# First attention's output projection with the weights stationary and 512 queries moving

### What does this kernel compute?

```python
q = jnp.einsum('btc,hcd->bhtd', x, Wq)      # k and v alike
scores = jnp.einsum('bhtd,bhsd->bhts', q, k) * scale + bias[None]
scores = jnp.where(causal[None, None], scores, jnp.float32(-jnp.inf))
w = jax.nn.softmax(scores, axis=-1)
out = jnp.einsum('bhts,bhsd->bhtd', w, v)
out = jnp.transpose(out, (0, 2, 1, 3)).reshape(x.shape[0], Tq, H * D)
return out @ Wp + bp                         # out: 512 x 1024 per sequence, Wp: 1024 x 128
```

### Which lines change?

The output projection is turned round. The weights are the stationary operand, and the 512 queries of a tile move; the product comes out channels by queries, in three fp32r products (high by high, low by high, high by low). A sequence is done in two parts of four pairs, the first in step 5 of its own sequence and the second in step 1 of the next one. ScalarE copies the result to `YT`, TensorE turns it back by four transposes in the following step, and VectorE adds all 512 tokens to `x` at once. The tile from `po` is now split in two: ScalarE writes the high part, VectorE the low part. The weights are split once, by VectorE, at the start.

```diff
-            RING = PAIRS + 4
+            PART = PAIRS // 2
+            RING = PART + 2
...
-                        def out_project(b, k):
-
-                            for q in range(PAIRS):
-                                s = (b * PAIRS + q) % RING
-                                y = nc.tensor.matmul(pm[:, 0:C], OT[:, s, k * P:(k + 1) * P], wp_sb[:, q, :],
-                                                     start=(q == 0), stop=(q == PAIRS - 1))
+                        def out_project(c):
+
+                            pe.wait_ge(ot_ok, PART * (c + 1))
+                            if c == 0:
+                                pe.wait_ge(wp_ok, 2)
+                            for p in range(PART * c, PART * c + PART):
+                                q, at = p % PAIRS, p % RING
+                                nc.tensor.matmul(pm[:], wph[:, q, :], OTh[:, at, :], start=(p % PART == 0), stop=False)
+                                nc.tensor.matmul(pm[:], wpl[:, q, :], OTh[:, at, :], start=False, stop=False)
+                                y = nc.tensor.matmul(pm[:], wph[:, q, :], OTl[:, at, :], start=False, stop=(p % PART == PART - 1))
                             y.then_inc(y_ok, 1)
+
+                        def turn_back(c, bank):
+
+                            pe.wait_ge(yt_ok, c + 1)
+                            for j in range(QT):
+                                z = nc.tensor.transpose(bank[:, j * P:(j + 1) * P], YT[:, j * P:(j + 1) * P], ident[:])
+                            z.then_inc(z_ok, 1)
...
-                            if closing(n):
+                            if projected(n) is not None:
                                 pe.wait_ge(vc_ok, units(n))
-                                out_project(n // PAIRS - 1, n % PAIRS - 1)
+                                out_project(projected(n))
+                            if projected(n - 1) is not None:
+                                pe.wait_ge(vc_ok, units(n))
+                                turn_back(projected(n - 1), pm)
...
-                        for k in range(QT):
-                            pe.wait_ge(x_ok, QT * (B - 1) + k)
-                            out_project(B - 1, k)
+                        out_project(2 * B - 1)
+                        turn_back(2 * B - 1, po)
...
+                        def take_high(n):
+                            act.wait_ge(mix_ok, n + 1)
+                            nc.scalar.activation(OTh[:, n % RING, :], po[:], ACT.Copy).then_inc(oth_ok, 1)
+
+                        def back(c):
+                            act.wait_ge(y_ok, c + 1)
+                            nc.scalar.activation(YT[:], pm[:], ACT.Copy).then_inc(yt_ok, 1)
...
                         def take(n):
-                            dve.wait_ge(mix_ok, n + 1)
-                            nc.vector.tensor_copy(OT[:, n % RING, :], po[:]).then_inc(ot_ok, 1)
-
-                        def add(b, k):
-                            dve.wait_ge(y_ok, QT * b + k + 1)
-                            r = x[:, b * QT + k, :]
-                            nc.vector.tensor_tensor(r, r, pm[:, 0:C], ALU.add).then_inc(x_ok, 1)
+                            dve.wait_ge(oth_ok, n + 1)
+                            nc.vector.tensor_tensor(OTl[:, n % RING, :], po[:], OTh[:, n % RING, :].bitcast(F),
+                                                    ALU.subtract).then_inc(ot_ok, 1)
+
+                        def add(c, bank):
+                            dve.wait_ge(z_ok, c + 1)
+                            if c % 2 == 1:
+                                dve.wait_ge(x_ok, c)
+                            r = x[:, c // 2 * QT:c // 2 * QT + QT, :]
+                            nc.vector.tensor_tensor(r, r, bank[:].rearrange("p (j c) -> p j c", c=C), ALU.add).then_inc(x_ok, 1)
```

More of the change, by code:

```diff
@@ L734, in wide_attention @@
                 PT = two("PT", [P, WIDTH])
-                OT = sbuf(ctx, f"{tag}OT", [P, RING, S])
+                OTh = sbuf(ctx, f"{tag}OTh", [P, RING, S], FR)
+                OTl = sbuf(ctx, f"{tag}OTl", [P, RING, S], FR)
+                wph = sbuf(ctx, f"{tag}wph", [P, PAIRS, C], FR)
+                wpl = sbuf(ctx, f"{tag}wpl", [P, PAIRS, C], FR)
+                YT = sbuf(ctx, f"{tag}YT", [P, S])
                 tick = sbuf(ctx, f"{tag}tick", [1, 8])
@@ L740, in wide_attention @@
                 names = ("proj_ok", "hi_ok", "lo_ok", "s_ok", "max_ok", "exp_ok", "inv_ok", "norm_ok", "t_ok", "ta_ok", "td_ok",
-                         "v_ok", "vc_ok", "mix_ok", "ot_ok", "y_ok", "x_ok")
+                         "v_ok", "vc_ok", "mix_ok", "oth_ok", "ot_ok", "wp_ok", "y_ok", "yt_ok", "z_ok", "x_ok")
                 (proj_ok, hi_ok, lo_ok, s_ok, max_ok, exp_ok, inv_ok, norm_ok, t_ok, ta_ok, td_ok,
-                 v_ok, vc_ok, mix_ok, ot_ok, y_ok, x_ok) = sems(ctx, tag, *names)
+                 v_ok, vc_ok, mix_ok, oth_ok, ot_ok, wp_ok, y_ok, yt_ok, z_ok, x_ok) = sems(ctx, tag, *names)
                 def bank_of(i, a):
@@ L768, in outs, with copied, projected @@
                     b, k = n // PAIRS, n % PAIRS
-                    return max(0, QT * (b - 1) + min(k, QT)) if b else 0
-                def closing(n):
-                    return n >= PAIRS and 1 <= n % PAIRS <= QT
+                    return (n + 2) // PAIRS + max(0, (n - 2) // PAIRS)
+                def copied(n):
+                    return (n + 3) // PAIRS + max(0, (n - 1) // PAIRS)
+                def projected(n):
+                    if n % PAIRS == PART + 1:
+                        return n // PAIRS * 2
+                    if n % PAIRS == 1 and n > PAIRS:
+                        return n // PAIRS * 2 - 1
+                    return None
                 with nc.Block() as block:
@@ L860, in _ @@
                                     pe.wait_ge(x_ok, outs(n - 1))
+                                if copied(n - 1):
+                                    pe.wait_ge(yt_ok, copied(n - 1))
                                 project(n + 1, 0)
@@ L945, in _ @@
                             m, run = n - 1, n < STEPS
+                            if m >= 1:
+                                take_high(m - 1)
                             if n + 1 < STEPS:
@@ L963, in _ @@
                                 exponential(n, 2, 1)
+                            if projected(n) is not None:
+                                back(projected(n))
+                            if run:
                                 exponential(n, 0, 1)
                                 exponential(n, 1, 1)
+                        take_high(STEPS - 1)
+                        back(2 * B - 1)
                     @block.vector
@@ L997, in take @@
                         def take(n):
-                            dve.wait_ge(mix_ok, n + 1)
-                            nc.vector.tensor_copy(OT[:, n % RING, :], po[:]).then_inc(ot_ok, 1)
-                        def add(b, k):
-                            dve.wait_ge(y_ok, QT * b + k + 1)
-                            r = x[:, b * QT + k, :]
-                            nc.vector.tensor_tensor(r, r, pm[:, 0:C], ALU.add).then_inc(x_ok, 1)
+                            dve.wait_ge(oth_ok, n + 1)
[7 more added lines that the diff above has]
+                            nc.vector.tensor_tensor(r, r, bank[:].rearrange("p (j c) -> p j c", c=C), ALU.add).then_inc(x_ok, 1)
                         low(0, 0)
                         low(0, 1)
+                        nc.vector.tensor_copy(wph[:], wp_sb[:]).then_inc(wp_ok, 1)
+                        dve.wait_ge(wp_ok, 1)
+                        nc.vector.tensor_tensor(wpl[:], wp_sb[:], wph[:].bitcast(F), ALU.subtract).then_inc(wp_ok, 1)
                         for n in range(STEPS + 1):
@@ L1036, in _ @@
                                 maximum(n, 0, 1)
-                            if closing(n):
-                                add(n // PAIRS - 1, n % PAIRS - 1)
+                            if projected(n - 1) is not None:
+                                add(projected(n - 1), pm)
                             if run:
@@ L1041, in _ @@
                         take(STEPS - 1)
-                        for k in range(QT):
-                            add(B - 1, k)
+                        add(2 * B - 1, po)
         def narrow_constants(ctx, tag, scale, w_kqv, b_dup, v_bias, p_full, p_bias, pick, slope, route_on):
```

### What did one profiled run look like?

How to read it: one execution, slowest core, us unless ns; L and a number is a source line. 1 busy time by engine, 2 the same in 40 slices (tenths; PEclk the granted TensorE clock), 3 DMA queues, 4 the chain that set the end, 5 groups by cost and what they waited for, 6 DMA issues and landing times. The chain is left out here.

```text
span 1758.0 us, 31967 instructions
## 1 busy us (share of the span) xinstructions
PE 1481.0 (84%) x10794; PEld 1108.5 (63%) x10794; DVE 1204.5 (69%) x4788; ACT 1071.2 (61%) x2593; POOL 792.2 (45%) x1104
## 2 busy tenths in 40 slices
PE   6869999999999999987740994799999999981795
PEld 5746677676767676756630894466666666651795
DVE  6648777777777777647651573688999999971452
ACT  5757667766676767634420341588888888870341
POOL 3435555555544555431545355111444454235365
PEclk9979999999999999998965897699999999995898
DMA  3900000000000000000102453000000000001352
GB/s 117 231 4 1 1 2 1 1 1 1 1 1 1 2 1 1 1 1 26 58 29 54 100 108 50 20 1 7 14 8 19 20 13 5 11 11 44 94 110 29
DMA packets 75938, 52.89 MB, mean 30 GB/s; under 512 B 6712, under 2 KB 69946, under 8 KB 75776
## 3 DMA queue, kind: packets, MB, share of 16 engines
q1 hardware_dynamic: 58784, 39.44, 8.0%
q0 software_dynamic: 15616, 10.23, 4.1%
q10 hardware_dynamic: 1376, 1.18, 0.2%
HBM read 28.25 MB, written 26.26 MB: 31 GB/s over the span
## 5 line engine op out<-in xcount | busy, mean ns | idle before, releaser
L783 POOL TENSOR_TENSOR a0prob<-a0prob,a0inv 128x512 f32<-128x512 f32 (+3 forms) x512 | 349.8, 720 | 325.0 <-DVE a0inv L989 325.0
L933 ACT ACTIVATE a0prob<-a0prob,a0nm 128x512 f32<-128x512 f32 (+3 forms) x512 | 281.7, 554 | 35.2 <-DVE a0nm L982 35.0
L1478 ACT ACTIVATE a1prob<-a1prob,a1nm 128x384 f32<-128x384 f32 (+3 forms) x512 | 252.2, 553 | 7.0 <-DVE a1nm L1585 5.7
L1585 DVE CUSTOM_DVE_ANT_0 a1prob<-a1ps,a1bias 128x256 f32<-128x256 f32 (+3 forms) x512 | 228.6, 485 | 14.5 <-issue 14.3
L982 DVE CUSTOM_DVE_ANT_0 a0prob<-a0ps,a0bias 128x512 f32<-128x512 f32 (+3 forms) x512 | 231.2, 482 | 1.2 <-issue 1.2
L1304 PE MATMUL a1pt<-ident,a1prob 128*128 128x128 f32 x1280 | 197.9, 285 | 31.4 <-DVE a1PT L1594 21.0
L1304 PEld LDWEIGHTS a1pt<-ident,a1prob 128*128 128x128 f32 x1280 | 145.6, 144 | 73.1 <-DVE a1PT L1594 37.2
L827 PE MATMUL a0pt<-ident,a0prob 128*128 128x128 f32 x1280 | 181.6, 281 | 5.1 <-POOL a0prob L783 4.4
L827 PEld LDWEIGHTS a0pt<-ident,a0prob 128*128 128x128 f32 x1280 | 141.6, 142 | 48.8 <-POOL a0prob L783 18.2
L835 PE MATMUL a0pm<-a0PT,a0V 128*64 128x512 f32 (+3 forms) x1024 | 157.7, 444 | 0.0
L995 DVE COPY a0PT<-a0pt 128x256 f32<-128x256 f32 (+1 forms) x256 | 136.8, 554 | 16.9 <-PE a0pt L827 16.9
(11 more groups left out here) (398 smaller groups left out, 3474.9 us busy)
## 6 DMA issues: line engine op xcount, KB each, us to landing
m1w<-in_W SPq DMA_DIRECT2D x24, 256.0 KB, 3.5
m2w<-in_W SPq DMA_DIRECT2D x24, 256.0 KB, 3.7
slots<-blank SPq DMA_DIRECT2D x16, 330.0 KB, 7.2
m1in<-slots SPq DMA_DIRECT2D x8, 330.0 KB, 3.2
m2in<-slots SPq DMA_DIRECT2D x8, 330.0 KB, 3.7
skew<-a0rows SPq DMA_DIRECT2D x1, 2056.0 KB, 9.1
a0bias<-skew SPq DMA_DIRECT2D x1, 2048.0 KB, 8.3
summed<-x SPq DMA_DIRECT2D x8, 256.0 KB, 2.3
```

The lines of the kernel that those rows point to most:

```text
L783: c = nc.gpsimd.tensor_tensor(s, s, inv[n % 2][a][:, i:i + 1].broadcast_to([P, (i + 1) * P]), ALU.mult)
L933: nc.scalar.activation(s, s, ACT.Exp, bias=negmax[n % 2][a][:, i:i + 1], scale=-1.0, accum_out=total[n % 2][a][:, i:i + 1]).then_inc(exp_o ...
L1478: nc.scalar.activation(s, s, ACT.Exp, bias=negmax[n % 2][a][:, i:i + 1], scale=-1.0).then_inc(exp_ok, 1)
L1585: nc.vector.tensor_tensor_reduce(out=prob[n % 2][a][:, START[i]:START[i] + w], in0=bank[:, at:at + w], in1=bias[:, n % G4 * G4 + a, S - w: ...
```

### How fast was the old version?

| | |
|---|---|
| median of 3 runs | 1758.3 us (1752.63 to 1759.89) |
| profiled execution: its time, and its span | 1760.05 us, 1758.0 us |
| TensorE matmul busy, whole span | 1481.0 us (84%) |
| VectorE, ScalarE, GpSimd busy, whole span | 69%, 61%, 45% |
| 400 to 500 us (inside the first attention): TensorE, VectorE, ScalarE, GpSimd busy | 100%, 74%, 70%, 50% |
| granted TensorE clock, 400 to 500 us | 1.00 of full speed |
| output projection, L844 | 512 matmul records, 64.8 us busy; 16 records (8 fp32 matmuls) of one group 2.02 us |

### What did the forecast say?

The prediction took TensorE to bound the first attention; a loop gain of 4 to 5 us and a tail gain of 2.5 us summed to 6.5 to 7 us less, 1751.5 us, with a range of 1744 to 1760 us.

### What happened to the run time?

The edit hardly moved the run time (-0.33%).

The kernel after takes 1752.03 us (median of 20 runs, 1746.79 to 1757.53), the kernel before 1758.05 us (20 runs, 1750.70 to 1762.01). The ratio is 0.9967, with a 95% interval of 0.9957 to 0.9976: between 4.2 and 7.6 us less.

What follows compares the result with a forecast made beforehand.

Steps and rivals of the forecast that it cites:

- TensorE bounds the loop, so its time counts in full: First attention: TensorE's matmul records leave no gap from 200 to 700 us at full clock.
- the mix's wait for VectorE's copy: Before the mix: about 0.15 us waiting for VectorE's copy of transposed probabilities, where projection and transposes are inserted.
- The loop, forecast to gain 4 to 5 us: First attention's steps: 28 closing steps' 50.8 us go, fifteen new pairs cost 46 us; gain 4 to 5 us.
- The old cost: Old output projection in the loop: 50.8 us for 28 closing steps, 1.81 us each.
- A pair of projection and turning back: In the loop: twelve fp32r matmuls and four transposes cost about 3.05 us a pair, 46 us for fifteen.
- the four transposes: Turning back in the loop: four transposes add about 0.45 us, from eight in 1.04 us.
- The tail, forecast at 2.5 us of gain: After the last copy: gain of 3.6 us, or little over 1 us if the clock falls; 2.5 counted.
- The chain: New tail: high part, low part, matmuls, copy, turn back and add, with hand-overs 6.8 us.
- The discount of about 1 us for a falling clock: Tail: gain counted as 2.5 us, not 3.6, as the clock may fall in TensorE's 1.4 us of idleness.
- The split rides in idle time: Step start: ScalarE's 0.6 us fits 0.84 us idle; otherwise 0.25 us a step, 1767 us (slower by over 0.5%: 0.10).
- ScalarE's wait for the projection is harmless: Projection step: ScalarE's last two exponentials come about 1.4 us later, but TensorE reaches the mix's end later still.
- Splitting the weights at the start is hidden: Kernel start: splitting the weights, about 2 us, falls into an idle stretch of VectorE.

### Why the prediction held, and where its terms were off

The kernel became 6.0 us faster in the medians (1758.05 to 1752.03 us), where 6.5 to 7 us were forecast. The main cause is twofold: TensorE spends less on the projection of a sequence, 6.1 us of step length in place of 7.1, and only half of the last sequence's projection is left for the tail. The old output projection lengthened 28 steps of the first attention by 1.79 us each, and its four groups for the last sequence stood in a tail of 10.43 us. The new one lengthens 15 steps by 2.71 us and 14 by 0.35 us, and leaves a tail of 6.51 us. In the traces that is 3.4 us less in the loop, though the loop took in half a sequence more (some 3 us), and 3.9 us less in the tail.

- **TensorE bounds the loop, so its time counts in full.** It held. Kernels that differ only in the output projection (the two, the new one in plain fp32, and the new one with the queries stationary) keep plain steps of 9.52 to 9.57 us, and a step grows by what TensorE gets in addition, less about 0.2 us: the new projection fills 2.92 us and lengthens its step by 2.71, the turning back 0.56 and 0.35. The 0.2 us fits the mix's wait for VectorE's copy, which is then hidden; 0.15 was forecast.
- **The loop, forecast to gain 4 to 5 us, gained 3.4.** The old cost, forecast at 1.81 us for each of 28 steps (50.8 us), was 1.79 (50.0 us). A pair of projection and turning back, forecast at 3.05 us, was 2.71 + 0.35 = 3.06; the fifteenth turning back cost 0.04 us, since TensorE waits for GpSimd behind it, so the fifteen pairs cost 45.6 us where 46 were forecast. In a pair the four transposes cost 0.56 us and not 0.45, and each of the two insertions hid 0.2 us and not 0.15, and that these cancel is luck. Without anything else the loop would have gained 4.4 us. The last 1.0 us went where nothing was forecast: a plain step is 9.558 us in the mean after, and 9.542 before, and 0.016 us in each of some 60 steps is 1 us. It isn't the split: with the split and the queries stationary again plain steps are 9.536 us in the mean, while turned in plain fp32, without the split, they are 9.551. What lengthens them in the turned kernels wasn't isolated, and with one trace each 0.01 us may be chance.
- **The tail, forecast at 2.5 us of gain, gave 3.9.** The chain was forecast at 6.8 us, a gain of 3.6 before any discount, and lasted 6.51. The discount of about 1 us for a falling clock was the error: after 1.51 us of idleness TensorE's products still started 0.23 us apart, as at full clock. The two mis-sized terms cancel, so that by luck the sum, 7.3 us in the traces against 6.5 to 7, came out nearer than either part.
- **The split rides in idle time.** It held. With the split alone put into the old kernel, the steps kept their lengths, and the time rose by 2.5 us (0.2 to 4.7), of which the trace shows 0.6 us in the tail and 0.3 in the loop. In the kernel after VectorE waits 42.0 us in all for ScalarE's high parts, and plain steps grew by no more than 0.016 us.
- **ScalarE's wait for the projection is harmless.** It held, with the delay mis-sized. In one projection step ScalarE idles 1.22 us and then copies the product, so its last two exponentials start some 1.8 us later, where 1.4 was forecast; VectorE's reciprocal behind them comes at 415.00 us, and TensorE ends its mix only at 415.7.
- **Splitting the weights at the start is hidden.** It held: the two instructions (0.68 and 1.23 us) run from 105.06 to 107.00 us, and VectorE's next work waits 0.67 us more. The first steps are no longer than before (7.39 and 13.48 us against 7.42 and 13.50).

Which part of the change gives the gain? Neither the turn nor the type does so alone in the loop. Turned but in plain fp32, four matmuls of 512 columns take 3.60 us in place of 2.92, and the kernel is 3.0 us (0.5 to 5.4) slower than before, although its tail is 3.9 us shorter. (fp32r is the type of the split products: one of 512 columns costs 0.227 us, a plain fp32 one 0.90.) In fp32r but unturned, 48 products of 128 columns take 5.48 us, and the kernel is 27.1 us (23.4 to 30.6) slower. The three products need long rows of moving columns, since one of 128 columns costs 0.11 us and one of 512 only 0.227 us.

What shortens the tail? Three things changed there at once: four pairs are left in place of eight, one addition stands at the end in place of four with TensorE waiting 0.38 us for each of the first three, and the product is turned. With the queries stationary again but the halving kept, the tail is 7.74 us, 2.7 us shorter than before though its products are slower. No run halves the old projection and changes nothing else. An estimate from its rows (two groups' matmuls, 4.0 us, a copy with its hand-over, 0.75, an addition of 0.69) makes that tail about 5.5 us, shorter than the new one's 6.51; but fifteen such halves in the loop would cost about 56 us (3.95 each, less the 0.2 that is hidden) against the old 50.0, so that form would come out near 1 us slower than before. The turn and the fp32r products are thus what pays for the halving in the loop; this last step is argued, not shown.

The Trainium skill, in "TensorE: Matmul & The Clock Gate", section "LDWEIGHTS (loading the stationary operand)", gives the time of a weight load in nanoseconds as its stationary columns divided by 1.2; for 128 columns that makes an estimate of 107 ns. The 0.11 us between products of 128 columns agrees with it, while the record of a single load lasts 0.19 us, as loads overlap in the records. That the load sets this distance is a reading: no run varied the stationary columns. Two loads of the kernel with the queries stationary, 0.11 us apart:

```profile
423.85 0.19 PEld L857 LDWEIGHTS a0pm<-a0wph,a0OTh 128*128 128x128 f32 x1
423.96 0.19 PEld L858 LDWEIGHTS a0pm<-a0wpl,a0OTh 128*128 128x128 f32 x1
```

The same page of the Trainium skill, section "Back-to-back issue gap", gives about 131 ns for a sustained matmul of 512 columns; the fp32r products here start 0.227 us apart, and the measurement decides.

What stays open: in the profiled pair the last transposes and the last mix took 4.52 us after the change and 6.70 before, 2.2 us less for the same work. The granted clock was 0.66 of full speed in the ten microseconds before the last mix's end in the old kernel, and 1.00 in the new. Three other kernels with the same work in that window had 0.83. With one trace each this isn't laid to the change. The stretches before and behind the attention, which aren't touched, moved too, by -1.4 and +2.6 us; behind it the five traces lie between 966.1 and 972.6 us.

### What carries over to other kernels?

Where TensorE bounds a stage, cost a matmul by the distance between starts, and for each shape: splitting an fp32 matmul into three fp32r products pays with 512 moving columns (2.92 against 3.60 us for the same four pairs) and loses badly with 128 (5.48 us). A copy for the split, on an engine that idles at the right place, is free in the loop and costs its full 0.6 us in the tail. Judge a change of layout on both: here more than half of the gain in the traces (3.9 of 7.3 us) came from a chain of a few instructions behind the last step, and part of that from how much work was left for it.

### What did the runs show of the hardware that was not expected?

- In the kernel after, TensorE kept full speed (granted clock 1.00) through 1.51 us of idleness in the tail, and through waits of 1.39 and 1.83 us shortly before. In the kernel before, the same two waits were followed by the mix at a lower clock (3.42 against 2.37 us), in nearly the same instructions. The kernels of the three experiments had these waits too, and in each the clock fell behind them, at a different point: their last fourteen transposes took 2.67, 3.23 and 3.04 us against 2.22, their last mix 3.49, 2.38 and 2.76 us.
- VectorE's idle time in front of the low part, put down to ScalarE, reached 58.2 us in the old kernel with the split, with step lengths unchanged within 0.01 us in the mean; without the split it had waited 25.8 us there for TensorE. A wait that only uses up idle time costs nothing, however large its total.
